# Expert tiles in two lists: the first choice hands its result and its row to the second choice's place

## The chip, the cores and the metric

The kernel runs on one core of a Trainium2 chip. A time is the device time of one execution in microseconds (us). The engines are TensorE (PE, with its weight loads listed apart as PEld), VectorE (DVE), ScalarE (ACT), GpSimd (POOL) and SyncE (SP). SP and POOL also issue the DMAs; SP's are plain copies, POOL's scatters go row by row to places read from a column of indices ("indirect").

## The reference

8192 tokens (128 x 64) of 128 channels pass through four residual layers: a graph layer, a mixture of eight experts, a second graph layer, a second mixture of eight experts. Only the two mixtures are touched here. Cut to what matters:

```python
probs = softmax(x @ router)                  # 8 experts
topk_probs, topk_idx = top_k(probs, 2)       # each token: a first and a second choice
gates = topk_probs / sum(topk_probs)
# layer 0: y_e = (silu(x @ w1_e) * (x @ w3_e)) @ w2_e       hidden width 341
# layer 1: y_e = gelu(x @ w1_e + b1_e) @ w2_e + b2_e        hidden width 512, plus a shared expert
x = x + gate_1 * y_first(x) + gate_2 * y_second(x)
```

All of it is in float32; x stands for the normalised row.

## The kernel before, in words

**Routing.** While the graph layer's tiles come out, DVE picks both choices of each token and counts ranks (`Router.choose`, `place`). HBM holds a buffer `rows` with a region for each expert. POOL scatters each normalised row (128 channels, the token's number, the gate: 130 words) to its first choice's place in 64 DMAs (`scatter`, `send`). `table` then makes, from the counts, a list of tiles: for each the first row (`first`) and the expert (`expert`), and `real_rows` says which rows of a tile are real.

**Tiles.** A tile is 256 rows of one expert. There are NT = 71 tiles in each mixture: first the full ones of first choices, then those where first and second choices meet, then the seconds, which lie behind the firsts in the same regions. POOL sends the 64 scatters of the second choices while the first tiles run, three after each tile (`experts_pool`), and SP waits for them before tile 25.

**One tile, by engine.** SP reads the tile's start from SBUF and loads 256 rows (`experts_sp`, L1438 to L1443), four buffers deep. PE turns them (`turn_in`, L1595); DVE copies the turned rows out of PSUM (`turned`, L1514); PE multiplies by the first weights (`up`: L1607 and L1608 in layer 0, L1610 in layer 1); ACT applies silu (L1575) or gelu (L1579); in layer 0 DVE multiplies the two halves (L1552); PE multiplies by the second weights (`down`, L1619); DVE adds the bias in layer 1 (L1526) and multiplies by the gate into one of 18 result buffers (`finish`, L1531). Before each tile DVE also copies the expert's weights out of the resident set (`weights`, L1504; in layer 1 the bias row too, L1503), at an offset that it first reads from SBUF (L1497). POOL scatters the tile's 256 results back in two DMAs (`give_back`, L1462) to one of two planes in HBM, one for each choice.

**The order.** Each engine's program is a written loop over tiles. On DVE the step of tile j is: `finish(j - 1)`, `weights(j + 1)`, the multiplications of tile j in layer 0, `turned(j + 1)`. On PE it is: `up` of all chunks, `down` of chunk 0, `turn_in(j + 1)`, `down` of the other chunks. There are two weight buffers.

**The end of a mixture.** From tile 54 on, SP fetches the first plane and DVE adds it to X between tiles. After the last tile's scatters have landed, SP fetches the second plane in 16 parts (`fetch_second`, L1660), which are added one by one (L1667), by POOL after layer 0 and by DVE after layer 1.

Of the kernel before, what the change touches and what calls it, by code (L numbers as in the profile page):

```python
# [5 lines left out]
F32 = mybir.dt.float32  # L6
# [740 lines left out]
NT = (2 * TOKENS + E8 * (TS - 1)) // TS  # L747
CAP = TOKENS + TS
ROW = P + 2
# [5 lines left out]
BLOCKS = 10  # L755
SPLIT = (True, True)
PURE = -(-(TOKENS - E8 * (TS - 1)) // TS)
FIRSTS = (TOKENS + E8 * (TS - 1)) // TS
EARLY = 54
RING = 18  # L760
FREE = 8
SENDS = 3
BEHIND = 14
# [8 lines left out]
K_IOTA = K_BASE + E8  # L772
K_J = K_IOTA + 32
K_J256 = K_J + 1
K_R2 = K_J256 + 1
K_OFF = K_R2 + 2
# [3 lines left out]
def route_constants():  # L780
    c = np.zeros((P, K_COLS), np.float32)
    i = np.arange(P)
    c[:, K_TRI:K_TRI + P] = i[:, None] < i[None, :]
    c[:, K_W8:K_W8 + E8 * GQ] = np.repeat(E8 - np.arange(E8), GQ)
    c[:, K_RESET:K_RESET + 2 * E8 * GQ] = np.tile(np.arange(GQ) > 0, 2 * E8)
    c[0, K_CARRY:K_CARRY + E8] = CAP * np.arange(E8)
    c[:, K_BASE:K_BASE + E8] = CAP * np.arange(E8)
    c[:, K_IOTA:K_IOTA + 32] = TS * np.arange(32)
    c[:, K_J] = i
    c[:, K_J256] = TS * i  # L790
    c[:, K_R2] = 2 * i
    c[:, K_R2 + 1] = 2 * i + 1
    c[:, K_OFF:K_OFF + E8] = np.arange(E8)
    return c
# [32 lines left out]
SENT = [16 * N if split else 32 * N for split in SPLIT]  # L827
# [8 lines left out]
class Router:  # L836


    def __init__(self, nc, S, K, t, ps, layer):
        self.nc, self.S, self.K, self.t, self.layer = nc, S, K, t, layer  # L840
        self.split = SPLIT[layer]
        self.ways = 2 if self.split else 1
        self.lg, self.rank = ps[5][:, 0:E8 * GQ], ps[7][:, 0:self.ways * E8 * GQ]
        self.total, self.limit = ps[5][:, 256:256 + self.ways * E8], ps[5][:, 272:272 + NT]

# [19 lines left out]
    def choose(self, dve, own, g, beside=lambda k: None):  # L865
# [45 lines left out]
        n = self.ways * E8 * GQ  # L911
        marks, i, e = self.marks(), r["i"][:, 0:n], r["e"][:, 0:n]
        if not self.split:
            own.chain(V.tensor_tensor(marks, r["o1"], r["o2"], ALU.add))
# [9 lines left out]
            [P, self.ways * E8, GQ]), ALU.add).then_inc(s("picked"), 1)  # L924
        dve.wait_ge(s("carried"), self.past("carried", g + 1))

    def marks(self):

        r = self.t["rt"]
        return r["o"] if self.split else r["s"]  # L930
# [13 lines left out]
    def count(self, pe, g):  # L944
# [6 lines left out]
        T.matmul(self.rank, self.K[:, K_TRI:K_TRI + P], self.marks(), start=True, stop=False)  # L951
        T.matmul(self.rank, ones, r["e"][:, 0:self.ways * E8 * GQ], start=False, stop=True).then_inc(self.s("rank"), 1)

    def place(self, dve, own, g):
# [5 lines left out]
        second = self.t["second"] if self.split else self.t["slot"][:, 1, :]  # L960
        n1 = own.inc(V.tensor_tensor(r["a"], self.rank[:, 0:one], r["o1"], ALU.mult))
        n2 = own.inc(V.tensor_tensor(r["b"], self.rank[:, (self.ways - 1) * one:self.ways * one], r["o2"], ALU.mult))
        dve.wait_ge(own.sem, n1)
        with self.nc.allow_low_precision(reason="whole numbers below 2**24"):
            V.tensor_reduce(self.t["slot"][:, 0, qs], group(r["a"]), AX.X, ALU.add).then_inc(s("slots"), 1)
            dve.wait_ge(own.sem, n2)
            V.tensor_reduce(second[:, qs], group(r["b"]), AX.X, ALU.add).then_inc(s("slots"), 1)

    def gates(self, dve, own, g, beside=lambda k: None):
# [4 lines left out]
        if self.layer == 1:  # L974
            V.tensor_scalar(self.t["pay"][:, qs, P + 1], c["e2"], -0.5, 0.5, ALU.mult, ALU.add).then_inc(s("gates"), 1)
            V.tensor_scalar(self.t["gate2"][:, qs], c["e2"], 0.5, 0.5, ALU.mult, ALU.add).then_inc(s("gates"), 1)
            return
# [13 lines left out]
        own.inc(V.tensor_copy(self.t["pay"][:, qs, P + 1], c["m1"]))  # L991
        own.chain(V.tensor_tensor(self.t["gate2"][:, qs], c["m1"], c["e2"], ALU.mult))
        V.nop().then_inc(s("gates"), 1)

    def scatter(self, pool, g, xs, ready, rest):
# [4 lines left out]
        for k in range(GQ // 2):  # L1000
            if k:
                rest(g, k)
            for q in range(g * GQ + 2 * k, g * GQ + 2 * k + 2):
                self.send(q, 0, xs).then_inc(self.s("sent"), 16)

    def mark_second(self, pool):

        self.all_sent(pool)
        self.nc.gpsimd.iota(self.t["payi"][:, :, P], pattern=[[1, N]], base=TOKENS, channel_multiplier=N
                            ).then_inc(self.s("marked"), 1)  # L1010
        self.nc.gpsimd.tensor_copy(self.t["pay"][:, :, P + 1], self.t["gate2"]).then_inc(self.s("marked"), 1)
        pool.wait_ge(self.s("marked"), 2 * (self.layer + 1))

    def send(self, q, k, xs):

        return self.nc.gpsimd.indirect_dma_start(  # L1016
            out=xs, out_offset=bass.IndirectOffsetOnAxis(ap=self.t["slot"][:, k, q:q + 1], axis=0),
            in_=self.t["pay"][:, q, :], in_offset=None, bounds_check=E8 * CAP - 1, oob_is_err=False)

    def all_sent(self, eng):  # L1020

        eng.wait_ge(self.s("sent"), sum(SENT[:self.layer + 1]))

    def table(self, dve, own):

        V, K, c, S, s = self.nc.vector, self.K, self.t["rc"], self.S, self.s
        tb = self.t["tb"]
        parts = 3 if self.split else 1
        n = parts * E8
        count, k, end, start, u, m, e, f = (tb[name][:, 0:n] for name in ("n", "k", "end", "start", "u", "m", "e", "f"))  # L1030
        j, j256 = K[:, K_J:K_J + 1], K[:, K_J256:K_J256 + 1]

        def by_part(ap):
            return ap.rearrange("p (k e) -> p k e", e=E8)

        def each_part(ap):
            return ap.unsqueeze(1).to_broadcast([P, parts, E8])
        one_base = K[:, K_BASE:K_BASE + E8]
        base = each_part(one_base)
        number = each_part(K[:, K_OFF:K_OFF + E8])  # L1040
        iota = K[:, K_IOTA:K_IOTA + 32]
        dve.wait_ge(s("total"), self.past("total", 1))
        if self.split:
            own.inc(V.tensor_tensor(count[:, 2 * E8:3 * E8], self.total[:, E8:2 * E8], one_base, ALU.subtract))
            own.chain(V.tensor_tensor(count[:, E8:2 * E8], self.total[:, 0:E8], one_base, ALU.subtract))
            own.inc(V.tensor_scalar(count[:, 0:E8], count[:, E8:2 * E8], 1.0 - TS, None, ALU.add))
            own.chain(V.tensor_tensor(count[:, 2 * E8:3 * E8], count[:, 2 * E8:3 * E8], count[:, E8:2 * E8], ALU.add))
        else:
            own.chain(V.tensor_tensor(count, self.total, one_base, ALU.subtract))
        cmp = tb["cmp"][:, 0:n * 32].rearrange("p (e i) -> p e i", i=32)  # L1050
        own.chain(V.tensor_tensor(cmp, count.unsqueeze(2).to_broadcast([P, n, 32]),
                                  iota.unsqueeze(1).to_broadcast([P, n, 32]), ALU.is_gt))
        own.chain(V.tensor_reduce(k, cmp, AX.X, ALU.add))
        if self.split:
            own.inc(V.memset(f[:, 0:E8], 0.0))
            own.chain(V.tensor_copy(f[:, E8:3 * E8], k[:, 0:2 * E8]))
            own.chain(V.tensor_tensor(k, k, f, ALU.subtract))
        own.chain(V.tensor_tensor_scan(end, self.t["ones"][:, 0:n], k, 0.0, ALU.mult, ALU.add))
        own.chain(V.tensor_tensor(start, end, k, ALU.subtract))
        own.inc(V.tensor_scalar(m, start, j, None, ALU.is_le))  # L1060
        if self.split:
            own.chain(V.tensor_tensor(start, start, f, ALU.subtract))
        own.chain(V.tensor_scalar(u, start, -float(TS), j256, ALU.mult, ALU.add))
        own.chain(V.scalar_tensor_tensor(out=m, in0=end, scalar=j, in1=m, op0=ALU.is_gt, op1=ALU.mult))
        whole = each_part(count[:, n - E8:n])
        own.inc(V.tensor_tensor(by_part(k), whole, by_part(u), ALU.subtract))
        own.chain(V.tensor_tensor(by_part(u), by_part(u), base, ALU.add))
        own.inc(V.tensor_tensor(k, k, m, ALU.mult))
        own.inc(V.tensor_tensor(u, u, m, ALU.mult))
        own.chain(V.tensor_tensor(by_part(e), number, by_part(m), ALU.mult))  # L1070
        own.chain(V.tensor_reduce(tb["v"], k, AX.X, ALU.add))
        V.tensor_scalar(tb["diag"], self.t["ident"], tb["v"], None, ALU.mult).then_inc(s("limits"), 1)
        with self.nc.allow_low_precision(reason="whole numbers below 2**24"):
            V.tensor_reduce(self.t["first"], u, AX.X, ALU.add).then_inc(s("first"), 1)
            own.chain(V.tensor_reduce(self.t["expert"], e, AX.X, ALU.add))
        if self.split:
            self.second_slots(own, count[:, E8:2 * E8], one_base, tb["f"][:, 0:E8], tb["look"])
        own.chain(V.memset(self.t["goal"], NOWHERE))

    def real_rows(self, dve, own):  # L1080
# [3 lines left out]
        for h in range(2):  # L1084
            own.chain(V.tensor_scalar(self.t["real"][:, :, h], self.limit, K[:, K_R2 + h:K_R2 + h + 1],
                                      None, ALU.is_gt))

    def second_slots(self, own, ahead, base, step, look):

        V, second = self.nc.vector, self.t["second"]  # L1090
        look = look.rearrange("p (q e) -> p q e", e=E8)
        own.inc(V.tensor_copy(step[:, 0:1], ahead[:, 0:1]))
# [1174 lines left out]
```

## Time and profile before

| | |
|---|---|
| median of 3 runs | 1322.38 us (1319.26 to 1323.3) |
| the profiled execution | 1321.19 us |
| its span in the trace | 1319.4 us |
| mean granted clock of TensorE | 0.951 |
| first mixture, first `up` to the last tile | 443.9 to 747.5 us |
| second mixture | 1014.9 to 1284.4 us |
| PE busy over the span | 81% |
| DVE, ACT, POOL busy | 68%, 42%, 50% |

The two mixtures fill 573 us of the span, and the rest is the eigenvectors, the two graph layers and the store. In a row of the time line a name stands for a whole group of buffers: `pay` is the region with tiles, weights and rows, `work` the small buffers, `bank` PSUM. A row that ends in `x8` is eight instructions merged, its duration runs from the first's start to the last's end. What stands in square brackets is how long the engine sat idle before the row, and what released it.

### The profile page before, as it was taken

The page shows a single profiled execution, that of the slowest core. Times are in us where ns is not written, and L with a number is a line of the kernel's source. Part 1 is how long each engine was busy: PE and PEld are TensorE (multiplying, and loading weights), DVE is VectorE, ACT ScalarE, POOL GpSimd, SP SyncE. Part 2 cuts the span into 40 slices and gives each one's busy share as a digit, 9 for nine tenths or more (in the row PEclk, how much of TensorE's full clock was granted, in tenths as well). Part 3 has the DMA queues.
Part 4 walks back from the last instruction along what each step waited for, and adds up shares of the span by engine and source line. Part 5 has one row for each costly group of instructions (what it writes and reads, how often), then busy time and mean ns, then how long its engine had stood idle before and what let it go on. Part 6 is the DMA issues. An engine that isn't in the chain of part 4 may idle for free. (4 is left out here: it accounts for less than half of the span.)

```text
span 1319.4 us, 24078 instructions
## 1 busy us (share of the span) xinstructions
PE 1067.4 (81%) x6500; PEld 905.1 (69%) x6500; DVE 901.9 (68%) x3796; ACT 549.8 (42%) x1613; POOL 654.5 (50%) x675
## 2 busy tenths in 40 slices
PE   3555686448884599999999687799999999999990
PEld 3555576436663488888888553367776998999980
DVE  5777679967787466666667596879864555556763
ACT  2556665504562122222222246555543444444440
POOL 2000000015457777777754494005457777777764
PEclk9999999999995799999999888989999999999995
DMA  9997000000111232222244250001112332223537
GB/s 200 430 430 308 2 1 0 1 0 1 32 39 45 75 79 79 83 79 80 77 117 124 80 227 1 16 1 35 36 40 63 87 88 82 86 87 99 146 95 254
DMA packets 59270, 125.58 MB, mean 95 GB/s; under 512 B 13132, under 2 KB 39637, under 8 KB 57600
## 3 DMA queue, kind: packets, MB, share of 16 engines
q0 software_dynamic: 20000, 73.21, 14.7%
q1 hardware_dynamic: 39136, 50.84, 14.5%
q8 instruction: 53, 0.87, 0.3%
q14 instruction: 81, 0.66, 0.2%
HBM read 50.83 MB, written 74.99 MB: 95 GB/s over the span
## 5 line engine op out<-in xcount | busy, mean ns | idle before, releaser
L1462 POOL DMA_INDIRECT planes<-work,goal x284 | 297.8, 1049 | 121.8 <-issue 52.3
L1016 POOL DMA_INDIRECT rows<-pay,slot x256 | 262.0, 1023 | 187.0 <-issue 64.2
L1619 PE MATMUL bank<-pay 128*128 128x128 f32 (+1 forms) x1988 | 273.4, 278 | 1.2 <-DVE pay L1552 1.2
L1619 PEld LDWEIGHTS bank<-pay 128*128 128x128 f32 (+1 forms) x1988 | 260.2, 191 | 12.3 <-DVE pay L1552 2.5
L1579 ACT ACTIVATE pay<-bank,pay 128x256 f32<-128x256 f32 x284 | 125.8, 475 | 146.2 <-PE bank L1610 146.2
L1575 ACT ACTIVATE pay<-bank 128x256 f32<-128x256 f32 (+1 forms) x213 | 81.6, 383 | 244.5 <-PE bank L1608 211.9
L1610 PE MATMUL bank<-pay 128*128 128x256 f32 x568 | 136.2, 383 | 3.7 <-DVE pay L1504 2.4
L1607 PE MATMUL bank<-pay 128*128 128x256 f32 (+1 forms) x426 | 128.3, 383 | 0.6 <-DVE pay L1514 0.6
L195 PE MATMUL bank<-u 63*64 63x2 f32 (+61 forms) x496 | 73.7, 255 | 67.2 <-DVE u L180 66.2
L1608 PE MATMUL bank<-pay 128*128 128x256 f32 (+1 forms) x426 | 127.6, 381 | 0.0
L1504 DVE COPY pay<-wreg 128x1066 f32 (+1 forms) x142 | 104.9, 738 | 30.5 <-issue 30.5
L1552 DVE TENSOR_TENSOR pay<-pay,bank 128x256 f32<-128x256 f32 (+1 forms) x213 | 88.4, 417 | 54.4 <-ACT pay L1575 54.0
L1610 PEld LDWEIGHTS bank<-pay 128*128 128x128 f32 x568 | 103.6, 192 | 15.6 <-DVE pay L1504 4.2
L195 PEld LDWEIGHTS bank<-u 63*64 63x64 f32 (+61 forms) x496 | 64.4, 217 | 72.7 <-DVE u L180 71.3
L1608 PEld LDWEIGHTS bank<-pay 128*128 128x128 f32 (+1 forms) x426 | 76.3, 179 | 16.7 <-issue 0.2
L714 POOL MEMSET work<- 128x868 f32 x1 | 0.8, 822 | 167.4 <-DVE u L350 167.4
L1607 PEld LDWEIGHTS bank<-pay 128*128 128x128 f32 (+1 forms) x426 | 71.1, 180 | 11.2 <-issue 1.1
L1895 ACT ACTIVATE work<-bank,wreg 128x512 f32<-128x512 f32 x64 | 44.0, 687 | 60.8 <-PE bank L1828 60.8
L1514 DVE COPY pay<-bank 128x256 f32<-128x256 f32 x142 | 59.5, 419 | 13.9 <-PE bank L1595 13.7
L1836 PEld LDWEIGHTS bank<-wreg,work 128*128 128x128 f32 x512 | 62.1, 192 | 8.2 <-issue 4.8
L1526 DVE TENSOR_TENSOR pay<-bank,pay 128x256 f32<-128x256 f32 x71 | 30.1, 424 | 54.9 <-PE bank L1619 54.9
L1836 PE MATMUL bank<-wreg,work 128*128 128x128 f32 x512 | 67.1, 279 | 0.0
(416 smaller groups left out, 2006.7 us busy)
## 6 DMA issues: line engine op xcount, KB each, us to landing
rows<-pay POOLq DMA_DIRECT2D x10, 3432.0 KB, 56.2
pay<-rows SPq DMA_DIRECT2D x142, 130.0 KB, 2.3
u<-planes SPq DMA_DIRECT2D x64, 256.0 KB, 3.0
planes<-work,goal POOLq DMA_INDIRECT x284
wreg<-in_w SPq DMA_DIRECT2D x1, 4264.0 KB, 24.8
wreg<-in_w SPq DMA_DIRECT2D x1, 4112.0 KB, 13.2
X<-in_x SPq DMA_DIRECT2D x2, 2048.0 KB, 20.2
rows<-pay,slot POOLq DMA_INDIRECT x256
```

What stands on the lines that cost most here:

```text
L195: T.matmul(out, A[0:rows, col:col + 1].to_broadcast([rows, N]), rhs, start=True, stop=True).then_inc(hp, 1)
L1016: return self.nc.gpsimd.indirect_dma_start(out=xs, out_offset=bass.IndirectOffsetOnAxis(ap=self.t["slot"][:, k, q:q + 1], axis=0), in_=sel ...
L1462: nc.gpsimd.indirect_dma_start(out=planes, out_offset=bass.IndirectOffsetOnAxis(ap=t["goal"][:, j * 2 + h:j * 2 + h + 1], axis=0), in_=t[" ...
L1504: V.tensor_copy(t["wst"][j % 2][:, 0:WB[layer]], W[:, bass.ds(expert * WB[layer], WB[layer])]).then_inc(s("w"), 1)
L1552: V.tensor_tensor(t["hh"][c][0:w, :], t["hs"][c][0:w, :], ps[c][0:w, TS:2 * TS], ALU.mult).then_inc(s("hh"), 1)
L1575: A.activation(t["hs"][c][0:w, :], ps[c][0:w, 0:TS], ACT.Silu).then_inc(s("hs"), 1)
L1579: A.activation(t["hh"][c], ps[c][:, 0:TS], ACT.Gelu, bias=t["wst"][j % 2][:, 2 * CH1 * P + c:2 * CH1 * P + c + 1]).then_inc(s("hh"), 1)
L1607: T.matmul(ps[c][0:n, 0:TS], w[:, a:a + n], x, start=True, stop=True)
L1608: T.matmul(ps[c][0:n, TS:2 * TS], w[:, HID0 + a:HID0 + a + n], x, start=True, stop=True).then_inc(s("up"), 1)
L1610: T.matmul(ps[c][:, 0:TS], w[:, c * P:(c + 1) * P], x, start=True, stop=True).then_inc(s("up"), 1)
L1619: ins = T.matmul(ps[4 + j % 2][:, h * P:(h + 1) * P], t["hh"][c][0:n, h * P:(h + 1) * P], t["wst"][j % 2][0:n, at + c * P:at + (c + 1) * P ...
L1836: ins = T.matmul(ps[4 + 2 * (i % 2)][:, q * P:(q + 1) * P], t["sh"][c][:, q * P:(q + 1) * P], t["WS"][:, (CH1 + c) * P:(CH1 + c + 1) * P], ...
```

## The change

1. The row in `rows` gets 132 words: number, second gate, first gate, and the place of the token's second choice. Each choice is ranked by itself, so the second choices have their own regions, in a second buffer `chained` of 258 words a row.
2. The tiles form two lists, one for each choice. Each list has 25 tiles of 256 rows of one expert and 11 tiles of two halves of 128 rows, each half with an expert of its own: 36 tiles, with 47 sets of weights. A mixture has 72 tiles and 94 sets.
3. A tile of the first list multiplies its result by the first gate, in place beside its row, and POOL scatters result, row, number and second gate to the second choice's place in `chained`. A tile of the second list loads those, and adds its own gated result to the first's. One plane takes the sum, and the seconds' 64 scatters and the first plane's fetch and additions go.
4. Between the lists SP waits until every scatter of the first list has landed, and until POOL's eight scatters of blank rows behind the ends of the second regions have (`blank_ends`).
5. The tile's buffers grow to 8 and hold the result too; the 18 result buffers go. There are four weight buffers. A tile of two halves copies two sets of weights, and its `up` runs in halves, as do its bias addition and gelu in layer 1.

The core of the diff:

```diff
+PURE = -(-(TOKENS - E8 * (TS - 1)) // TS)
+MIXED = (TOKENS + E8 * (P - 1)) // P - 2 * PURE
+MIXED += MIXED % 2
+LIST = PURE + MIXED // 2
+SETS = PURE + MIXED
+NT = 2 * LIST
+NS = 2 * SETS
-ROW = P + 2
+ROW = P + 4
+LONG = 2 * P + 2
-RING = 18
+RING = 8
+WAYS = 4
...
 def experts_sp(...):
     for j in range(NT):
-        if route.split and j == PURE:
-            sp.wait_ge(S("route_sent_second"), 16 * N * sum(SPLIT[:layer + 1]))
-        at = sp.value_load(t["first"][j:j + 1, 0:1], min_val=0, max_val=E8 * CAP - TS)
+        if j == LIST:
+            sp.wait_ge(S("route_blanked"), 16 * E8 * (layer + 1))
+            for r in range(RING):
+                sp.wait_ge(s(f"back{r}"), past(f"back{r}", 32 * uses(r, LIST)))
+        rows, lo, hi = (xs, P, FULL) if j < LIST else (chained, 0, LONG)
+        ats = [sp.value_load(t["first"][n:n + 1, 0:1], ...) for n in sets_of(j)]
...
 def experts_pool(...):
+    route.blank_ends(pool, chained)
+    for j in range(NT):
+        out, width, column, last = (chained, LONG, P + AT_NEXT, E8 * CAP - 1) if j < LIST else (plane, P, P + AT_ID, TOKENS - 1)
...
     def weights(j):
-        expert = dve.value_load(t["expert"][j:j + 1, 0:1], min_val=0, max_val=E8 - 1)
-        V.tensor_copy(t["wst"][j % 2][:, 0:WB[layer]], W[:, bass.ds(expert * WB[layer], WB[layer])])
+        for n in sets_of(j):
+            expert = dve.value_load(t["expert"][n:n + 1, 0:1], min_val=0, max_val=E8 - 1)
+            if n >= WAYS:
+                dve.wait_ge(s("down"), past("down", tile_of(n - WAYS) + 1))
+            V.tensor_copy(t["wst"][n % WAYS][:, 0:WB[layer]], W[:, bass.ds(expert * WB[layer], WB[layer])])
...
     def finish(j):
-        V.tensor_tensor(t["ysb"][j % RING], y, gate, ALU.mult).then_inc(s("ys"), 1)
+        if j < LIST:
+            V.tensor_tensor(row[:, :, 0:P], y, row[:, :, P + AT_G1:P + AT_G1 + 1].to_broadcast([P, 2, P]), ALU.mult)
+        else:
+            for h in range(2):
+                ins = V.scalar_tensor_tensor(out=row[:, h, 0:P], in0=y[:, h, :], scalar=row[:, h, P + AT_G2:P + AT_G2 + 1],
+                                             in1=row[:, h, 0:P], op0=ALU.mult, op1=ALU.add)
...
+                if split(j):
+                    A.activation(t["hh"][c][:, 0:P], ps[c][:, 0:P], ACT.Gelu, bias=bias[0])
+                    A.activation(t["hh"][c][:, P:TS], ps[c][:, P:TS], ACT.Gelu, bias=bias[1])
...
     def up(j, c):
+        for k, set_no in enumerate(sets_of(j)):
+            w = t["wst"][set_no % WAYS]
+            to = slice(k * P, (k + 1) * P) if split(j) else slice(0, TS)
+            ins = T.matmul(ps[c][0:n, to], w[:, a:a + n], x[:, to], start=True, stop=True)
...
-        if j + 1 < NT:
+        if j + 1 < NT and j + 1 != LIST:
             turn_in(j + 1)
         for c in range(1, n_c):
             down(j, c)
+        if j + 1 == LIST:
+            turn_in(LIST)
```

What DVE is given for one tile of layer 0 before (`bank5` and `bank4` hold the `down` results, `bank0` to `bank2` the `up` results, `bank6` the turned rows):

```order
L1531 TENSOR_TENSOR work<-bank5,pay 128x256 [waits tile_freed,tile_down]
L1497 TENSOR_LOAD ints
L1497 ISA x2
L1504 ISA [waits tile_down]
L1504 COPY pay<-wreg 128x1066
L1552 TENSOR_TENSOR pay<-pay,bank0 128x256 [waits tile_down,tile_hs]
L1552 TENSOR_TENSOR pay<-pay,bank1 128x256 [waits tile_down,tile_hs]
L1552 TENSOR_TENSOR pay<-pay,bank2 85x256 [waits tile_down,tile_hs]
```

And in the changed kernel, in the step that copies the weights of a tile of two halves:

```order
L1545 TENSOR_TENSOR pay<-bank5,pay 128x2x128 [waits tile_down]
L1508 TENSOR_LOAD ints
L1508 ISA x2
L1515 ISA [waits tile_down]
L1515 COPY pay<-wreg 128x1066
L1508 TENSOR_LOAD ints
L1508 ISA x2
L1515 ISA [waits tile_down]
L1515 COPY work<-wreg 128x1066
L1572 TENSOR_TENSOR work<-work,bank0 128x256 [waits tile_down,tile_hs]
L1572 TENSOR_TENSOR work<-work,bank1 128x256 [waits tile_down,tile_hs]
L1572 TENSOR_TENSOR work<-work,bank2 85x256 [waits tile_down,tile_hs]
```

A second read and a second copy stand ahead of the three multiplications on which PE's `down` waits.

SP's queue at tile 25 of the kernel before, where it waits for the second choices' rows:

```order
L1443 DMA pay<-rows 128x260
L1438 TENSOR_LOAD ints [waits route_sent_second]
L1438 ISA x2
L1443 ISA [waits tile_ys,tile_goal,tile_t]
L1443 DMA pay<-rows 128x260
```

And SP's queue at the change of lists in the changed kernel (`tile_back0` to `tile_back7` count the landed scatters of the eight buffers):

```order
L1472 DMA pay<-rows 128x132
L1467 TENSOR_LOAD ints [waits tile_back4,tile_back3,tile_back5,tile_back2,tile_back6,tile_back1,tile_back7,tile_back0,route_blanked]
L1467 ISA x2
L1474 ISA [waits tile_back4]
L1474 DMA pay<-chained 128x2x258
L1467 TENSOR_LOAD ints
```

The read of a tile's start, and with it the load, now stands behind all scatters of the first list, the last tile's among them.

## Rows read from the trace of the kernel before

**Rows 1.** Busy time by window: us, PE, PEld, DVE, ACT, POOL, clock, DMA share, GB/s.

```profile
443.90:450.24 6.34, 6.29 (x26) 5.19 (x27) 2.38 (x6) 1.15 (x3) 4.96 (x5) 0.66 0.27 74
...
545.00:680.00 135.00, 134.14 (x828) 119.08 (x827) 87.81 (x224) 36.62 (x96) 101.26 (x97) 1.00 0.30 86
...
443.90:747.50 303.60, 302.35 (x1843) 268.09 (x1844) 200.55 (x509) 82.46 (x214) 213.00 (x201) 0.99 0.31 86
...
1014.90:1284.40 269.50, 267.07 (x1844) 251.46 (x1844) 164.49 (x435) 125.83 (x284) 205.82 (x197) 0.99 0.33 96
```

**Rows 2.** Time line, one tile of layer 0: start, us, engine, line, operation.

```profile
565.97 0.60 PE L1607 MATMUL bank<-pay 128*128 128x256 f32 x2
566.17 0.42 DVE L1531 TENSOR_TENSOR work<-bank,pay 128x256 f32<-128x256 f32 x1 [0.40 <-PE bank L1619]
...
566.93 0.72 DVE L1504 COPY pay<-wreg 128x1066 f32 x1 [0.34 <-issue]
...
567.56 0.41 DVE L1552 TENSOR_TENSOR pay<-pay,bank 128x256 f32<-128x256 f32 x1
...
568.35 0.63 PEld L1619 LDWEIGHTS bank<-pay 128*128 128x128 f32 x4
...
570.20 0.60 PE L1607 MATMUL bank<-pay 128*128 128x256 f32 x2
```

**Rows 3.** Time line, one tile of layer 1.

```profile
1187.42 1.89 PE L1610 MATMUL bank<-pay 128*128 128x256 f32 x8
1187.62 0.42 DVE L1526 TENSOR_TENSOR pay<-bank,pay 128x256 f32<-128x256 f32 x1 [0.92 <-PE bank L1619]
...
1188.05 1.77 ACT L1579 ACTIVATE pay<-bank,pay 128x256 f32<-128x256 f32 x4 [1.96 <-PE bank L1610]
1188.08 0.42 DVE L1531 TENSOR_TENSOR work<-pay 128x256 f32<-128x256 f32 x1
1188.92 0.23 DVE L1503 COPY pay<-pay 128x128 f32 x1 [0.42 <-issue]
...
1189.06 0.69 DVE L1504 COPY pay<-wreg 128x1028 f32 x1
...
1189.81 1.50 PE L1619 MATMUL bank<-pay 128*128 128x128 f32 x12
1190.01 0.43 DVE L1514 COPY pay<-bank 128x256 f32<-128x256 f32 x1 [0.19 <-PE bank L1595]
...
1191.15 1.68 PE L1610 MATMUL bank<-pay 128*128 128x256 f32 x7
```

**Rows 4.** Time line, end of the first mixture.

```profile
747.84 0.43 DVE L1531 TENSOR_TENSOR work<-bank,pay 128x256 f32<-128x256 f32 x1 [0.20 <-PE bank L1619]
749.04 0.98 POOL L1462 DMA_INDIRECT planes<-work,goal  x1 [1.85 <-DVE work L1531]
750.33 0.98 POOL L1462 DMA_INDIRECT planes<-work,goal  x1 [0.30 <-issue]
752.56 16.93 SPq L1660 DMA_DIRECT2D u<-planes  x14
```

**Rows 5.** Time line, start of the first mixture.

```profile
438.74 0.25 POOL L1009 IOTA pay<- 128x64 int32 x1 [1.47 <-DMA rows<-pay,slot]
...
439.61 11.93 SPq L1443 DMA_DIRECT2D pay<-rows  x5
...
442.65 0.69 PE L1595 MATMUL bank<-consts,pay 128*128 128x128 f32 x2 [11.65 <-DMA pay<-rows]
...
443.95 1.19 PE L1607 MATMUL bank<-pay 128*128 128x256 f32 x2 [0.61 <-DVE pay L1514]
```

**Rows 6.** Page, DMA issues: operation, count, KB each, median us to landing.

```profile
pay<-rows SPq DMA_DIRECT2D x142, 130.0 KB, 2.3
u<-planes SPq DMA_DIRECT2D x64, 256.0 KB, 3.0
```

**Rows 7.** Line 1459 (POOL frees a result buffer): who waited, us in total, times.

```profile
DVE work L1531: 8.5, 5
```

More of the change, by code:

```diff
@@ L910, in choose @@
         dve.wait_ge(own.sem, n)
[L911 to L914, printed above, removed]
+        n = 2 * E8 * GQ
+        marks, i, e = r["o"], r["i"], r["e"]
         n = own.inc(V.tensor_tensor_scan(i, self.K[:, K_RESET:K_RESET + n], marks, 0.0, ALU.mult, ALU.add))
@@ L1020, in all_sent @@
     def all_sent(self, eng):
-        eng.wait_ge(self.s("sent"), sum(SENT[:self.layer + 1]))
+        eng.wait_ge(self.s("sent"), SENT * (self.layer + 1))
     def table(self, dve, own):
[L1026 to L1031, printed above, removed]
@@ L1058, in table @@
[L1058 to L1064, printed above, removed]
@@ L1065, in table, with by_list @@
[L1065 to L1068, printed above, removed]
+        V, K, s, tb = self.nc.vector, self.K, self.s, self.t["tb"]
+        count, a, cum = tb["count"], tb["a"], tb["cum"]
+        begin, end, u, m, w = (tb[name] for name in ("begin", "end", "u", "m", "w"))
+        def by_list(ap):
+            return ap.rearrange("p (l e) -> p l e", e=E8)
@@ new lines, in table @@
+        half_begin, half_end = by_kind(begin)[:, :, 1, :], by_kind(end)[:, :, 1, :]
+        dve.wait_ge(s("total"), self.past("total", 1))
+        V.tensor_scalar(self.t["ends"], self.total[:, E8:2 * E8], K[:, K_J:K_J + 1], None, ALU.add).then_inc(s("ends"), 1)
+        own.chain(V.tensor_tensor(by_list(count), by_list(self.total), base.unsqueeze(1).to_broadcast([P, 2, E8]), ALU.subtract))
+        own.chain(V.tensor_tensor(cmp, count.unsqueeze(2).to_broadcast([P, 2 * E8, 32]), steps(K[:, K_WHOLE:K_WHOLE + 32]),
+                                  ALU.is_gt))
@@ new lines, in table @@
+        own.inc(V.tensor_tensor(w, end, place, ALU.is_gt))
+        own.chain(V.tensor_tensor(u, place, begin, ALU.subtract))
+        own.inc(V.tensor_tensor(m, m, w, ALU.mult))
+        own.chain(V.tensor_tensor(u, u, size, ALU.mult))
+        own.chain(V.scalar_tensor_tensor(out=by_kind(u)[:, :, 1, :], in0=by_list(cum), scalar=float(TS),
+                                         in1=by_kind(u)[:, :, 1, :], op0=ALU.mult, op1=ALU.add))
+        own.inc(V.tensor_tensor(by_kind(w), by_list(count).unsqueeze(2).to_broadcast([P, 2, 2, E8]), by_kind(u), ALU.subtract))
```

447 lines of the change are left out of this document (213 added, 234 removed).

## The prediction

> **What bounds the kernel now.** I read the busy time by windows first, to see which engine fills the two mixtures. In 135 us in the middle of the first, PE is busy for 134.14 us at full clock [rows 1], while DVE has 88 us of work, ACT 37 and POOL 101. The reader is to see that nothing but PE ends a tile there: relief on POOL or DVE buys nothing, and whatever makes PE late is paid in full. Then the time line of one tile. In layer 0 the first matmul of a tile stands at 565.97 and the next tile's at 570.20, a pitch of 4.23 us [rows 2]; in layer 1 at 1187.42 and 1191.15, 3.73 us [rows 3]. 71 tiles of these make 300.3 and 264.8 us, and the two stretches are 303.6 and 269.5 us long [rows 1]. Of the 3.3 and 4.7 us left over, about 2.1 and 1.7 are the first tile after a pause, which runs at the lower clock level (below); so at most some 4 us of other waits are there to win. Third, the time lines of the start and end of the first mixture, since the change puts such an end and such a start into the middle of each.
>
> **One more tile.** 72 tiles instead of 71: 4.23 + 3.73 = 8.0 us on PE, with nothing to hide it, as every tile is run whether its rows are real or not.
>
> **The change of lists.** SP now loads tile 36 only after the scatters of tile 35 have landed, and behind that load stand PE's transposes and all of its `up`. No such pause lies inside a mixture of the kernel before; its two halves are there at the ends. At the end of the first mixture, the gate multiplication starts at 747.84, 0.20 after PE's end, which is then at 747.64; POOL's two scatters start at 749.04 and 750.33, and SP issues the plane's fetch at 752.56 [rows 4]: 4.9 us from PE's end to the landed rows and SP's next issue. At the start of the mixture the rows have landed at 438.74 (POOL goes on there), SP issues the load at 439.61, because it first reads the tile's start, PE transposes at 442.65 and multiplies at 443.95 [rows 5]: 0.9 + 3.0 + 1.3 us. The load from the new buffer is 258 KB instead of 130; a load of 130 KB lands in 2.3 us and one of 256 KB in 3.0 [rows 6], so I add 0.7. Sum: 10.8 us, less some 0.3 for transposes that every tile has, 10.5 us. In layer 1 a second DVE operation stands ahead of the scatter, 0.46 us (1187.62 to 1188.08 [rows 3]): 11.0 us.
> The pause also costs clock. After 11.65 us of idle PE [rows 5] the first tile took 6.34 us at a mean granted clock of 0.66 [rows 1], between the levels 1.2 and 2.4 GHz, and 4.23 at full clock: 2.1 us. I count it in both layers: 2 x 2.1. Together 25.7 us. Below: 18 us, if the clock stays up (4.2 less), the tile's start is read in the shadow of the wait (1.7) and the doubled load is no slower (1.4). Above: 29 us, if rows of 1032 bytes instead of 512 take a microsecond more to land and SP's nine waits some tenths.
> The Trainium skill ("DMA: Bandwidth & Descriptors", section "Anatomy of one DMA — SWDGE (gpsimd) path") gives a DMA a fixed part near 2 us and a part by bytes at 436 KB per us. By that rule the doubled load would cost 0.3 us more and not the 0.7 of the rows, and the forecast would be 0.8 us lower; the sum goes by the rows.
>
> **Tiles of two halves, 22 in each mixture.** Three things are added to each.
> PE: `up` runs as twice as many matmuls of half the columns. Eight of 256 columns take 1.89 us, 0.236 each, and twelve of 128 take 1.50, 0.125 each [rows 3]. Sixteen halves would be 2.00 us against 1.89 in layer 1, twenty-four 3.00 against 2.83 in layer 0: 0.11 and 0.17 us more. Each of these rows holds one matmul's latency, which a merged run pays once, so I take half of it, 0.05 and 0.08 us a tile. The weight loads, twice as many, keep that pace in `down` already.
> DVE, layer 0: the second copy stands ahead of the three multiplications. The first copy starts 0.76 us after the operation ahead of it (566.17 to 566.93) because of the read; the second's read can run beside the first copy, so it starts at about 567.69 and ends at 568.41. The first multiplication then goes from 568.3 to 568.74 instead of 567.56 to 567.97, and PE, whose load of `down` weights starts at 568.35 [rows 2], waits 0.4 us. The other two multiplications follow their silu as before. With the 0.08 of PE, and some 0.08 in the second list's `finish` for two operations of 128 columns (0.23 each for the copy of that size [rows 3]) in place of one of 0.42: 0.5 us, 22 times, 11 us.
> DVE, layer 1: a second bias copy and weight copy, 0.23 + 0.69, of which 0.09 overlap as now: 0.83 us [rows 3]. The turned rows are copied by 1190.44 now, PE needs them at about 1191.05, so 0.6 is free; 0.2 of the copy remains, and halved bias additions (some 0.08 more, as above) bring it to 0.3. ACT has eight gelus for four. They take 1.77 us in steps of 0.43 now [rows 3], paced by PE; that is 0.44 each; a half may take from half to all of it, so a tile of eight from 1.8 to 3.5 us against PE's 3.73. Halfway, 0.33 us each, the last ends just as its `down` needs it. I take 0.3 us, 22 times, 6.6 us.
> Together 17.6 us. Below: nothing, if DVE's slack takes the second copy. Above: 33 us, if the second read is not hidden (0.34 in layer 0, 0.42 in layer 1 [rows 2, 3]) and the whole copy beyond the slack of 0.3 and 0.6 is paid: (1.06 - 0.33) and (1.34 - 0.6), 22 times each.
>
> **What goes.** DVE waited 8.5 us in five places for a result buffer to come free [rows 7]; that ring is gone. Of the leftover above, 4 us can be of that kind; I take all 4 (from 0 to 4). The 64 scatters of second choices, POOL's work beside the first tiles, and the 16 early additions on DVE lie beside a full PE: nothing. POOL's eight blank scatters start while the first tiles run and have landed long before tile 36. The end of each mixture stays: one plane in 16 parts behind the last scatter, as before. Longer rows in the routing's 64 scatters, the two lists in the table, and the larger clearing at the start are hidden as their forerunners are: the last first-choice scatter, not the table, releases the first tile.
>
> **The sum.** 1321.2 (the profiled execution, 1.2 under the median shown and between its runs) + 8.0 + 25.7 + 17.6 - 4 = 1368.5 us.
>
> **The rivals.**
> *The halves are free.* DVE idles in each tile and its queue runs ahead; then only the tile and the change of lists are paid: 1321.2 + 8.0 + 25.7 + 2.9 (PE's pace) - 4 = 1353.8. Against it: in layer 0 only 0.3 us lies between the first multiplication and PE. Chance 0.19.
> *The halves cost their upper bound*, with reads in the open and gelus that cost nearly as much as whole ones: 1368.5 + 15 = 1384. The first copy's 0.34 us of exposed read speaks for it. Chance 0.14.
> *POOL sets the pace of the first list.* If a scatter's time goes by bytes, rows of 1032 instead of 512 bytes make 1.96 us of 0.98, and with 0.3 between two [rows 4] a tile needs 4.5 us of POOL: 0.3 and 0.8 more than PE, 36 times each, 39 us, in place of that list's half of the stalls: about 1398. For it: nothing in the rows, since all scatters move nearly the same bytes. Chance 0.08.
> *Not slower.* The pitch of 4.23 and 3.73 could be not PE's own but slowed by POOL's scatters and by DVE; with fewer of these each tile would have to be 47/143 = 0.33 us shorter to make up for the additions, about 1321. Against it: the matmuls stand back to back at full clock. Chance 0.04.
>
> **How the numbers follow.** The forecast has 0.55, with 1356 to 1382 as its own range. The range that should hold the time 8 times in 10 runs from 1345, where the pause is at its lower bound and the stalls are gone (1321.2 + 8 + 18 + 3 - 4 = 1346, with nothing for the halves but PE's pace), to 1390, where the halves' upper bound meets the pause's (1387). Less than 0.3% is what a measurement of this kernel can't tell from no change: faster by more than that 0.02, within it 0.02, slower 0.96, the first two from the last rival.
>
> **What would show it.** In the profile after: PE idle for some 9 to 11 us once in the middle of each mixture, ended by a load from the chained buffer, and the next tile at a clock near 0.66; the pitch of full tiles at 4.23 and 3.73 us in both lists; a pitch of about 4.7 and 4.0 in the eleven last tiles of each list, with PE's `down` waiting for DVE's multiplication in layer 0 and `up` for the turned rows in layer 1; scatters of 1032 bytes near 1 us. It is wrong if the full tiles' pitch moves, if the pause is under 7 us or over 14, or if the tiles of two halves keep the pitch of the others.

## The result, and the profile after

| | before | changed |
|---|---|---|
| median, on the same chip | 1320.6 us (1318.14 to 1324.9, 8 runs) | 1364.56 us (1360.3 to 1366.54, 8 runs) |
| ratio to before | | 1.0326, 95% interval 1.0307 to 1.0346 |
| span of the profiled execution, mean granted clock | 1319.4 us, 0.951 | 1361.9 us, 0.940 |
| PE, DVE, ACT, POOL busy | 81, 68, 42, 50% | 80, 68, 41, 40% |

The changed kernel is slower, by 44.0 us between these medians where 47.3 had been forecast. The span grew by 42.5 us. I read where by the first `up` of every tile in both traces, and take as excess of a tile what its pitch lies above that of the full tiles, 4.23 us in the first mixture and 3.73 in the second.

| term | predicted | by the pitches |
|---|---|---|
| one more tile | +8.0 | +8.0 (full tiles keep 4.23 and 3.73 in both lists) |
| change of lists, pause | +21.5 | +21.0 (10.34 and 10.69) |
| change of lists, clock | +4.2 | +4.5 (the tile behind it: 5.85 and 6.63 us) |
| tiles of two halves, first mixture | +11.0 | +6.8 (22 tiles, mean 4.53 us) |
| tiles of two halves, second mixture | +6.6 | +4.2 (22 tiles, mean 3.92 us) |
| waits for a result buffer | -4.0 | -4.4 (1.5 and 2.9 us in before, its 23rd to 25th tile) |
| first tile of the second mixture | 0 | -1.6 (3.80 us, before 5.45) |
| what precedes, lies between and follows the mixtures | 0 | +2.1, -0.7, +2.5 |

The first of the last three is no effect of the change that these traces could show. The routing's first scatter of rows starts at 336.2 us in the trace of before and at 338.9 in that of after; in the traces of the six experiments on the changed kernel, whose instructions up to there are all the same, it lies anywhere between 336.0 and 340.2, and in the two on before at 338.9 and 340.2.

The windows, as in [rows 1] (us, PE, PEld, DVE, ACT, POOL, clock, DMA share, GB/s): the pause between the lists in the first mixture, the tile behind it, the first tile of the second mixture, and the tile behind its pause.

```profile
604.11:612.91 8.80, 0.00 (x1) 0.01 (x1) 0.42 (x1) 0.00 (x0) 1.95 (x2) 0.67 0.16 34
614.22:620.05 5.83, 5.83 (x26) 4.90 (x27) 2.31 (x5) 1.15 (x3) 0.00 (x0) 0.73 0.72 181
1037.81:1041.62 3.81, 3.81 (x26) 3.60 (x27) 1.09 (x3) 1.77 (x4) 0.00 (x0) 1.00 0.34 69
1185.00:1191.61 6.61, 6.60 (x26) 5.89 (x27) 1.25 (x3) 1.90 (x4) 0.00 (x0) 0.56 0.80 206
```

PE does nothing for 8.8 us, and the clock is lower in the tile that follows, as it was in the first tile of before [rows 1]. The pause itself, in the time line of the change of lists in the first mixture (start, us, engine, line, operation, idle time before it and its releaser), answers to [rows 4] and [rows 5] put behind each other:

```profile
603.72 0.39 PE L1645 MATMUL bank<-work 85*128 85x128 f32 x2
604.15 0.42 DVE L1545 TENSOR_TENSOR pay<-bank,pay 128x256 f32<-128x256 f32 x1 [0.80 <-PE bank L1645]
605.43 0.97 POOL L1494 DMA_INDIRECT chained<-pay,goal  x1 [1.98 <-DVE pay L1545]
606.71 0.98 POOL L1494 DMA_INDIRECT chained<-pay,goal  x1 [0.30 <-issue]
609.80 4.51 SPq L1474 DMA_DIRECT2D pay<-chained  x4
...
612.91 0.69 PE L1617 MATMUL bank<-consts,pay 128*128 128x128 f32 x2 [8.80 <-DMA pay<-chained]
...
614.22 1.19 PE L1631 MATMUL bank<-work 128*128 128x256 f32 x2 [0.62 <-issue]
```

From PE's end at 604.11 to its next `up` at 614.22 it is 10.1 us: 5.7 to SP's issue, 3.1 for the load, 1.3 for turning the rows. In the second mixture it is 6.2, 3.1 and 1.3 us. The load is hardly slower than the one of half the bytes in [rows 5] (3.0 us), so the 0.7 us set aside for that were not there. The medians of the page, issue to landing, show a smaller difference than [rows 6] as well:

```profile
pay<-chained SPq DMA_DIRECT2D x50, 258.0 KB, 3.2
u<-plane SPq DMA_DIRECT2D x32, 256.0 KB, 5.7
pay<-rows SPq DMA_DIRECT2D x50, 132.0 KB, 2.7
```

A tile of two halves in the first mixture, around its second weight copy; to be held against [rows 2]:

```profile
554.19 0.39 PE L1631 MATMUL bank<-work,pay 128*128 128x128 f32 x2
...
554.39 0.43 DVE L1545 TENSOR_TENSOR pay<-bank,pay 128x256 f32<-128x256 f32 x1 [0.47 <-PE bank L1645]
...
555.15 0.72 DVE L1515 COPY work<-wreg 128x1066 f32 x1 [0.33 <-issue]
...
555.93 0.72 DVE L1515 COPY pay<-wreg 128x1066 f32 x1
...
556.56 0.74 DVE L1572 TENSOR_TENSOR work<-work,bank 128x256 f32<-128x256 f32 x2
...
557.03 0.30 PEld L1645 LDWEIGHTS bank<-pay,work 128*128 128x128 f32 x2 [0.24 <-DVE work L1572]
```

The second copy starts 0.78 us behind the first, so its read lies beside the first copy, as forecast. The multiplication starts 2.17 us behind the finish (1.39 in [rows 2]), and the load of the first `down` weights waits for it, but 0.24 us and not the 0.4 of the forecast. The pitch here is 4.5 us.

In the second mixture it is the `up` of the next tile that comes late. Its first weight load follows the copy of the turned rows, which stands behind both weight copies; this is one of the slower half tiles (4.15 us, most take 3.86 to 3.90). The last rows are the first three of the next tile's eight gelus:

```profile
1150.40 0.42 DVE L1526 COPY work<-bank 128x256 f32<-128x256 f32 x1
...
1150.89 0.30 PEld L1631 LDWEIGHTS bank<-work 128*128 128x128 f32 x2 [0.28 <-issue]
...
1151.64 0.37 ACT L1599 ACTIVATE work<-bank,work 128x128 f32<-128x128 f32 x1 [1.97 <-PE bank L1631]
...
1151.91 0.36 ACT L1600 ACTIVATE work<-bank,pay 128x128 f32<-128x128 f32 x1
...
1152.16 0.37 ACT L1599 ACTIVATE work<-bank,work 128x128 f32<-128x128 f32 x1
```

### The profile page after: what moved, and what is told of

Same layout as the page of the kernel before. It is cut to its first block, busy times and chain, and to the rows that moved or that the text cites. A ratio compares the mean times of both kernels' runs of the same rounds, so it can differ in the third digit from the quotient of the medians.

```text
span 1361.9 us, 25101 instructions
## 1 busy us (share of the span) xinstructions
PE 1090.6 (80%) x6992; PEld 935.0 (69%) x6992; DVE 923.4 (68%) x3837; ACT 562.3 (41%) x1708; POOL 546.2 (40%) x563
## 4 chain that ended last, share of the span: by engine, by line
PE 64%; DVE 17%; issue 10%; DMA 3%; POOL 2%; ACT 2%; SPq 0%; DVEq 0%; POOLq 0%; ACTq 0%
PE bank L1645 17%; PE bank L1631 16%; PE bank L1634 7%; PE bank L1842 4%; PE bank L1850 4%; PE bank L195 3%; PE bank L1617 2%; PE bank L1801 2%; DMA u<-plane 2%; PE bank L865 1%; DVE bnh L1698 1%; DVE u L180 1%; DVE u L171 1%; DVE u L166 1%; PE bank L389 1%
## 5 line engine op out<-in xcount | busy, mean ns | idle before, releaser
L1004 POOL DMA_INDIRECT rows<-pay,slot x128 | 126.2, 986 | 148.9 <-DVE pay L972 38.5
L1494 POOL DMA_INDIRECT plane<-pay x100 | 103.7, 1037 | 122.0 <-DVE pay L1549 102.9
L1631 PE MATMUL bank<-work,pay 128*128 128x256 f32 (+3 forms) x672 | 149.2, 332 | 2.3 <-DVE work L1526 2.0
L1645 PE MATMUL bank<-pay,work 128*128 128x128 f32 (+1 forms) x1022 | 149.8, 278 | 0.2
L1494 POOL DMA_INDIRECT chained<-pay x100 | 111.0, 1110 | 97.1 <-DVE pay L1545 78.1
L1645 PE MATMUL bank<-work 128*128 128x128 f32 (+1 forms) x994 | 147.0, 279 | 1.1 <-DVE work L1572 1.0
L1631 PE MATMUL bank<-work 128*128 128x256 f32 (+3 forms) x644 | 146.3, 337 | 1.4 <-issue 1.2
L1645 PEld LDWEIGHTS bank<-pay,work 128*128 128x128 f32 (+1 forms) x1022 | 135.5, 191 | 6.8 <-DVE work L1572 3.3
L1645 PEld LDWEIGHTS bank<-work 128*128 128x128 f32 (+1 forms) x994 | 133.1, 193 | 7.6 <-DVE work L1572 4.1
L1631 PEld LDWEIGHTS bank<-work,pay 128*128 128x128 f32 (+1 forms) x672 | 106.1, 187 | 11.4 <-issue 1.9
L1631 PEld LDWEIGHTS bank<-work 128*128 128x128 f32 (+1 forms) x644 | 103.4, 188 | 10.8 <-issue 2.5
L1526 DVE COPY work<-bank 128x256 f32<-128x256 f32 x144 | 60.4, 420 | 41.9 <-PE bank L1617 41.2
L1634 PE MATMUL bank<-work,pay 128*128 128x256 f32 (+3 forms) x288 | 72.1, 332 | 0.0
L1634 PE MATMUL bank<-work 128*128 128x256 f32 (+3 forms) x276 | 69.5, 334 | 0.0
```

The lines of the kernel that those rows point to most:

```text
L1004: return self.nc.gpsimd.indirect_dma_start(out=xs, out_offset=bass.IndirectOffsetOnAxis(ap=self.t["slot"][:, q:q + 1], axis=0), in_=self.t ...
L1494: nc.gpsimd.indirect_dma_start(out=out, out_offset=bass.IndirectOffsetOnAxis(ap=goal, axis=0), in_=t["xin"][j % RING][:, h, 0:width], in_o ...
L1526: V.tensor_copy(t["xte"][j % 2], ps[6][:, 0:TS]).then_inc(s("xt"), 1)
L1631: ins = T.matmul(ps[c][0:n, to], w[:, a:a + n], x[:, to], start=True, stop=True)
L1634: ins = T.matmul(ps[c][0:n, to3], w[:, HID0 + a:HID0 + a + n], x[:, to], start=True, stop=True)
L1645: ins = T.matmul(ps[4 + j % 2][:, h * P:(h + 1) * P], t["hh"][c][0:n, h * P:(h + 1) * P], w[0:n, at + c * P:at + (c + 1) * P], start=(c == ...
```

## The experiments

Each ran five rounds beside before on the same chip; a ratio is to before. All but the last two edit the changed kernel (ratio 1.0326), the last two edit before.

**The second copy cut to a column.** Which part of the halves is DVE's copy, and which PE's narrow products? The read of the second offset goes with the copy, and in the second mixture the second bias row is cut to a column too.

```diff
 for n in sets_of(j):
+    if n != sets_of(j)[0]:
+        ...
+        V.tensor_copy(t["wst"][n % WAYS][:, 0:1], W[:, 0:1]).then_inc(s("w"), 1)
+        continue
     expert = dve.value_load(...)
```

> Leaves out the second choice of weights: in a tile of two halves VectorE copies only one column of the second weight set (and of its bias) in place of 0.72 us and more; the tensor products and all waits stay. Theory A: of the 11.0 us that the 44 tiles of two halves cost over full tiles, the second copy on VectorE makes the larger part (0.31 us a tile in the first mixture, 0.19 in the second), and the 24 narrower products, at 0.111 us each where 12 wide ones take 0.216, make about 0.09 us a tile there and 0.06 in the second. Then the half tiles fall to about 4.32 and 3.80 us, and the time by 22 x 0.22 + 22 x 0.13 = 7.7 us, to about 1357 us. Theory B: the narrow products are all of it: no change, 1364.5 us. Theory C: the copy is all of it: 11 us less, 1353.5 us.

Measured: 1356.12 us, ratio 1.0273 [1.0247, 1.0300], theory A. By the pitches a half tile falls to 4.29 and 3.79 us, its excess from 11.0 to 2.5 us in all, 8.5 us less. What stays, 0.06 us a tile in both mixtures, is what sixteen or twenty-four narrow products cost more than wide ones, together with whatever else runs in halves (weight loads, bias additions, gelus). In the time line of such a tile no multiplication is late:

```profile
565.18 0.72 DVE L1522 COPY pay<-wreg 128x1066 f32 x1 [0.33 <-issue]
...
565.81 0.15 DVE L1513 COPY work<-wreg 128x1 f32<-128x1 f32 x1
565.87 0.41 DVE L1579 TENSOR_TENSOR work<-work,bank 128x256 f32<-128x256 f32 x1
...
566.78 0.30 PEld L1652 LDWEIGHTS bank<-work 128*128 128x128 f32 x2
```

The multiplication starts 0.69 us behind the copy's start, as in [rows 2] with 0.63, and PE's load shows no idle time before it.

**The second copy behind the multiplications** (first mixture). Is it enough to get it out of their way?

```diff
-            weights(j + 1)
+            weights(j + 1, slice(0, 1) if layer == 0 else slice(None))
         ...                       # three multiplications
+            if layer == 0:
+                weights(j + 1, slice(1, 2))
             turned(j + 1)
```

> In the first mixture the second weight copy of a tile of two halves is made behind VectorE's three multiplications of the tile before, not ahead of them; the second mixture is as it was. Theory A: most of the 0.31 us of a half tile comes from the multiplications standing behind two copies, which holds back the last products of the tile before; behind them the copy lies beside these products, and the excess falls to the 0.1 us of the narrow products: 22 x 0.2 = 4 to 5 us less, about 1360 us. Theory B: the next tile waits for the copy wherever it stands (its first product waits for both sets): no change, or a little more, 1364 to 1367 us.

Measured: 1383.96 us, ratio 1.0461 [1.0439, 1.0482], about 18 us slower than the changed kernel: theory A is refuted, and B far too mild. A half tile takes 5.33 us. The next tile's first product needs both copies and the turned rows, whose copy (L1526) now stands behind the second weight copy. The bracket names the weight copy, but that ends at 566.34, and the turned rows' copy at 566.75, 0.1 us before PE goes on:

```profile
565.62 0.72 DVE L1515 COPY work<-wreg 128x1066 f32 x1 [0.34 <-issue]
...
566.33 0.42 DVE L1526 COPY work<-bank 128x256 f32<-128x256 f32 x1
...
566.85 0.46 PE L1633 MATMUL bank<-work,pay 128*128 128x128 f32 x2 [0.80 <-DVE work L1515]
```

Against the 4.29 us with the cut copy, the place that the change chose pays 0.25 us for the copy, and this one 1.04, 0.80 of it as idle time ahead of the first product. A place behind the turned rows' copy was not tried.

**The second copy between the first and second multiplication** (first mixture).

```diff
     V.tensor_tensor(t["hh"][c]..., ALU.mult).then_inc(s("hh"), 1)
+    if c == 0 and j + 1 < NT:
+        weights(j + 1, slice(1, 2))
```

> In the first mixture the second weight copy of a tile of two halves stands between VectorE's first and second multiplication of the tile before. With the copy cut to a column a half tile took 4.29 us, with it ahead of all three multiplications 4.54, behind them 5.33. Theory A: a copy costs what it holds back of the work that TensorE waits for; behind the first multiplication it lies where VectorE waits for ScalarE, and the first products of the second weight matrix have their input: about 4.3 us a half tile, 22 x 0.25 = 5.5 us less than the changed kernel, about 1359 us. Theory B: VectorE has no room for it anywhere in a tile: the second and third multiplications come late by most of the 0.72 us, and the half tile stays at 4.5 us or more, 1364 us or slower.

Measured: 1363.26 us, ratio 1.0307 [1.0281, 1.0333]. That can't be told from the changed kernel by the times; by the pitches the first list's half tiles gain 1.2 us in all (4.44 instead of 4.55) and the second list's lose 0.1. Theory B is the nearer one. The second multiplication has become the late one:

```profile
567.02 0.80 DVE L1515 COPY work<-wreg 128x1066 f32 x1 [0.26 <-issue]
...
567.73 0.73 DVE L1572 TENSOR_TENSOR work<-work,bank 128x256 f32<-128x256 f32 x2
...
568.19 0.30 PEld L1647 LDWEIGHTS bank<-work 128*128 128x128 f32 x2 [0.18 <-DVE work L1572]
```

In front of the copy stands its read, no longer hidden by another copy: 0.26 us idle. In none of the three places does DVE have the room for all of the copy.

**Without the chaining.** Does everything at the change of lists come from the wait for the first list's scatters?

```diff
-        if j == LIST:
-            sp.wait_ge(...)       # blanks, and every back{r}
-        rows, lo, hi = (xs, P, FULL) if j < LIST else (chained, 0, LONG)
-        ats = [sp.value_load(...) for n in sets_of(j)]
+        rows, lo, hi = xs, P, FULL
+        ats = [sp.value_load(...) for n in sets_of(j % LIST)]
         ...
```

with the usual order of `finish` and `turn_in` at that place. The wait, the chained load and the changed order go together; the run does not tell their shares apart.

> Leaves out the chaining: the second list loads the first list's places from the rows that routing wrote (second results are therefore those of the first choice's tokens), waits for nothing of the first list, and PE and VectorE keep their usual order over the change of lists; scatters and half tiles stay. Theory A: the change of lists costs a pause (10.3 and 10.7 us by the pitch of the tiles) and a slow next tile (1.6 and 2.9 us at the lower clock), 25.5 us together, and all of it goes: about 1339 us, with a pitch of 4.23 and 3.73 us at the 36th tile. Theory B: the clock falls for a reason other than the pause, and only the pause goes: 21.0 us, 1343.5 us. Theory C: the wait is only moved, since the first list's last scatters still hold buffers: a wait of some us stays on the loads of the second list, and the time is over 1350 us.

Measured: 1340.22 us, ratio 1.0129 [1.0105, 1.0153]: 24.3 us less by the medians and 26 by the ratios, theory A. PE goes from one list to the next without a rest:

```profile
605.00 0.39 PE L1640 MATMUL bank<-work 85*128 85x128 f32 x2
605.22 0.60 PE L1626 MATMUL bank<-work 128*128 128x256 f32 x2
```

Here and in the other experiments on the changed kernel, the stretch from the last tile to the end of the span stays at 40.6 to 41.1 us (38.7 before, 39.0 in the two variants of before). What the change added at the end is thus not the chaining's. 1.6 of the 2.5 us stand behind the last store, in one instruction of POOL's sequencer, `DRAIN` (before, then changed; duration in ns as minimum, median and maximum):

```profile
L2027 POOLq DRAIN  x1: 3344/3344/3344, 1315.8 to 1315.8; - x1
L2041 POOLq DRAIN  x1: 4976/4976/4976, 1356.7 to 1356.7; - x1
```

It takes 3.34 us in all three traces of before and its variants, and 4.98 in all seven of the changed kernel and its variants; what makes it longer was not tried, and stays open. The plane fetches are no evidence of another cause. In the run without the chaining they take a median of 5.7 us to land, but the 3.0 of [rows 6] counts 32 early fetches with the 32 behind the mixtures; these last alone, L1660 before, take

```profile
DMA to landing us min/median/max: 2.6/4.9/12.0
```

**TensorE kept busy in the pause.** Is the slow tile behind the pause the clock?

```diff
         if j + 1 == LIST:
+            for _ in range(36):
+                T.matmul(ps[7][:, 0:P], t["ident"], t["ident"], start=True, stop=True)
             turn_in(LIST)
```

> While TensorE waits between the lists it makes 36 products of 128 x 128 of constants into an unused bank (about 8 us at 0.22 us each); nothing else is changed. Theory A: the next tile is slow because the granted clock falls to its lower level while TensorE rests: with these products it stays at 1.0, the tile after each change of lists takes 4.2 and 3.7 us in place of 5.85 and 6.63, and the time falls by 4.5 to 5 us, to about 1360 us; the pause itself stays at 10 us. Theory B: the clock falls all the same, the products then take 0.43 us each, 15 us, and end after the load has landed: the pause grows by 5 us in each mixture, and the time is about 1375 us. Theory C: the slow tile comes from the refilling of the pipeline and not from the clock: no change.

Measured: 1360.73 us, ratio 1.0298 [1.0274, 1.0322], about 4 us less: theory A. Windows of the products and of the tile behind the pause:

```profile
602.30:610.50 8.20, 8.20 (x74) 8.02 (x72) 0.42 (x1) 0.00 (x0) 1.95 (x2) 1.00 0.12 26
612.29:616.58 4.29, 4.29 (x26) 3.83 (x27) 2.31 (x5) 1.15 (x3) 0.00 (x0) 1.00 0.70 190
```

At 1.0, the upper level of 2.4 GHz, the tile takes 4.29 us in place of 5.83 at 0.73. In the second mixture the tile behind the pause takes 3.80 us in place of 6.63. The pitch over the first pause is 14.27 us, 0.3 less than without the products: 10 us of wait remain.

**Both, busy pause and copy between.**

> The changed kernel with both: 36 products of constants in the pause between the lists, and the second copy between the first and second multiplication in the first mixture. If the two effects are apart (the clock after a pause, -3.8 us as measured, and the place of the copy, -5.5 us as expected), the sum is about 1355 us. If the copy has no room, it is 1361 us.

Measured: 1360.01 us, ratio 1.0271 [1.0244, 1.0297]. The clock's part is there in full, the copy's as small as alone. By its median it is the fastest version of the changed kernel that leaves nothing out, though its interval overlaps that of the busy pause alone, and 2.7% slower than before.

**Before, with 19 result buffers and a busy TensorE ahead of the first tile.** Can the waits that the change took away, and the slow first tile, be dealt with where they stand?

```diff
-RING = 18
+RING = 19
     ...
+        for _ in range(34):       # first mixture only
+            T.matmul(ps[7][:, 0:P], t["ident"], t["ident"], start=True, stop=True)
     turn_in(0)
```

> The kernel before with two edits: its results go through 19 buffers in place of 18, and TensorE makes 34 products of 128 x 128 of constants into an unused bank while it waits 11.65 us for the first tile of the first mixture. Theory A: the waits at tiles 23 to 25 (1.5 and 2.9 us) were for a result buffer and go, most of them, and the first tile no longer runs at the lower clock (2.1 us): 4 to 6 us less than before, about 1316.5 us. Theory B: the waits are for the scatters themselves and come one tile later with the same size, and only the clock gives: 1320 us. Theory C: the products at the lower clock last longer than the wait and hold the first tile back: 1322 us or more.

Measured: 1318.69 us, ratio 0.9954 [0.9933, 0.9975]. The pitches of tiles 23 to 25 are 4.22 to 4.23 and 3.73 us: in this trace the buffer waits, 4.4 us, are gone with one more buffer. The clock's part failed. The products end 2.45 us before the rows are there, and the tile is slow all the same (first row; the second is the second mixture's first tile, where nothing was filled):

```profile
446.19:452.17 5.98, 5.98 (x26) 4.94 (x27) 2.38 (x6) 1.15 (x3) 4.46 (x6) 0.71 0.34 96
1016.60:1022.05 5.45, 5.45 (x26) 4.79 (x27) 1.10 (x3) 1.90 (x4) 3.78 (x4) 0.69 0.19 61
```

**The same, with every rest ahead of a first tile filled.**

```diff
     if layer == 1:
+        busy(3)
         pe.wait_ge(S("a1_xsh"), TILES)
+    else:
+        busy(44)
     turn_in(0)
+    busy(2 if layer == 0 else 5)
```

> The kernel before with 19 result buffers, and products of constants in every rest of TensorE ahead of a first tile: in the first mixture 44 in place of 34 (the 34 ended 2.45 us before the tile's rows were there, and the tile still took 5.98 us) and two after the rows are turned; in the second mixture three ahead of turning the first tile's rows (a rest of 0.85 us) and five after it (1.30 us). Theory A: the lower clock follows the rest itself, the first tiles take about 4.3 and 3.8 us in place of 5.98 and 5.45, and the time is 1.7 + 1.7 us under the run with 34 products, about 1315 us. Theory B: the clock falls at these places whatever TensorE does, and nothing is gained: 1318.7 us. Theory C: the longer row of products holds back the first turn: 1 us slower, 1319.5 us.

Measured: 1317.14 us, ratio 0.9945 [0.9926, 0.9963]. Both first tiles are at 1.0, as theory A has it:

```profile
447.35:451.65 4.30, 4.30 (x27) 3.84 (x27) 2.38 (x6) 1.15 (x3) 3.38 (x4) 1.00 0.38 96
1014.92:1018.73 3.81, 3.81 (x27) 3.60 (x28) 1.10 (x3) 1.77 (x4) 2.90 (x4) 1.00 0.16 52
```

For the first mixture that is the filler's doing: in all nine other traces this tile has a clock between 0.58 and 0.71. The second mixture's first tile was once at 1.00 without filler, in the changed kernel above, so for it one trace shows little.

The median falls by 1.6 us, less than the 3.3 us of these two tiles. In this trace waits for a result buffer are back, 1.1 us of them by the pitches (the second mixture's 25th tile takes 4.65 us); who waited for the freed buffer, us and times, 8.5 in five places before [rows 7] and none with 34 products:

```profile
DVE work L1531: 3.0, 4
```

The rest is less than the runs of either version differ among themselves (1311.91 to 1323.53 us with 34 products, 1313.85 to 1318.2 with 44). This version beats both kernels, before by about 0.5%.

## Why the prediction was right

The mechanism and the sign held, and the time came out 4 us under the forecast, inside its own range. That it came so near is in part luck: the halves alone were counted 6.6 us too high, and 2.5 us at the end that were not foreseen, with 2.1 us at the start that are no effect of the change, made up for much of it.

- *What bounds the kernel.* PE ends a full tile: 4.23 and 3.73 us stand unchanged in both lists, with POOL's work down from 654.5 to 546.2 us. Neither rival that rests on another engine came true: a scatter of rows of 1032 bytes takes 0.98 us in the time line above, as one of 512 bytes in [rows 4], so POOL does not pace the first list.
- *One more tile.* As forecast, 8.0 us, read from the unchanged pitch; no experiment took it away by itself.
- *The change of lists.* 25.7 forecast, 25.5 by the pitches, and 24 to 26 us went when the chaining was left out. Errors in it nearly cancel. In the pause of the first mixture, the doubled load cost 0.1 us and not 0.7, and the way from PE's end to SP's issue was 5.7 us where 5.8 had been added up (4.9 and 0.9); against that, the 0.3 us taken off for the transposes were not there: PE's end lies 4.46 us behind the tile's first `up`, 0.2 more than the pitch of a full tile. The clock cost 1.6 and 2.9 us where 2.1 had been counted twice; that the two add up to 4.5 is luck too, for without filler the same two tiles cost 3.4 to 5.0 us in other traces. That this share is the clock was shown by filling the pause. The Trainium skill ("DMA: Bandwidth & Descriptors", section "Anatomy of one DMA — SWDGE (gpsimd) path") states its rule for DMAs that GpSimd issues, and these loads are SP's. Carried over to them, it gives an estimate of 0.3 us for the doubled load: nearer to the 0.1 us of the pause than the 0.7 of the rows, and no nearer than these to the 0.5 us between the medians (3.2 and 2.7).
- *The halves.* This is the mis-sized term: 17.6 us forecast, 11.0 measured, 8.5 of them the second copies'. Its step for DVE in the first mixture counted 0.4 us of wait for the first multiplication, where 0.24 stands in the trace, and 0.08 us for split operations in the second list's `finish`, where the second list's half tiles are no slower than the first's (4.52 and 4.55). PE's pace was counted 0.08 and 0.05 us, and the cut copy leaves 0.06 in both. In the second mixture 0.3 us was taken and 0.19 came, and 0.13 of that went with the second copies, for which 0.2 had been counted. The eight gelus, which the step placed just in time, run in pairs of about 0.37 us each at a step of 0.25 and hold up nothing in the tiles that I read.
- *What goes.* All of the 4 us of leftover were buffer waits, 4.4 us by the pitches. One more buffer took all of them away in one trace, and about three quarters in the other, without the change.
- *Not foreseen.* The 2.5 us at the end, where the prediction had said that the end of each mixture stays as it was; 1.6 of them are the longer `DRAIN`, whose cause is open. The first tile of the second mixture was at 1.0 in this trace, where all eight others without filler have it at 0.69 or 0.70: the 1.6 us that this gives back are this execution's, and not the change's. The same holds for the 2.1 us at the start, which differs from run to run by more than that.

## What to carry to other kernels

A dependence of a whole list on a whole other list is priced from the same trace, by putting the end of a stage behind its start; the pause then costs a second time, in the clock of the tile that follows, and filler work gives only that second part back. A copy on an engine that is not the bound costs what it holds back in the queue, not its length: the same 0.72 us cost about 0.25 in one place of a tile and 1.04 in another. Before a restructuring for the sake of a wait, try one more buffer: here that took most of the wait away with a one-line edit.

## What the runs showed of the hardware

- In the run with 34 products, the first tile had a mean granted clock of 0.71 after rests of 2.45 and 0.61 us, behind 9 us of work. With the busy pause, rests of 0.72 and 0.62 us left the next tile at 1.0. Rests of 0.85 and 1.2 to 1.3 us ahead of the second mixture's first tile went with 0.69 or 0.70 in eight traces and 1.00 in one.
- Some copies of DVE took longer, and they are those across the gap between two scatters of POOL, not those beside a scatter. In the changed kernel's first mixture, the 23 of 94 weight copies that lie wholly beside a scatter take 0.72 us, as the one at 555.93 above does (beside a scatter from 555.62 to 556.77). The two of over 0.85 us span the whole gap of 0.31 us, as below in the half tile of 5.10 us. In before, five of the ten copies of the first mixture that span such a gap took 0.90 to 1.00 us, and five 0.72; what decides it is not shown.

```profile
560.18 1.03 POOL L1494 DMA_INDIRECT chained<-pay,goal  x1 [2.14 <-DVE pay L1545]
...
560.78 0.97 DVE L1515 COPY work<-wreg 128x1066 f32 x1 [0.41 <-issue]
...
561.51 1.08 POOL L1494 DMA_INDIRECT chained<-pay,goal  x1 [0.31 <-issue]
```

- Scatters of 1032-byte rows and of 512-byte rows take POOL nearly the same time: medians of 0.99 and 0.98 us, over 100 of full tiles each.
